# Graph-attention kernel on TensorE: reciprocal and scaling of the probabilities tile by tile

**Profile.** One profiled execution on the slowest core, in us unless ns is written; L12 is line 12 of the kernel. 1 busy time (PEld: TensorE's weight loads), 2 busy tenths in 40 slices (PEclk: granted clock), 3 DMA queues, 4 the chain that ended last, 5 costly groups with the idle time before them and its releaser, 6 DMA issues.

```text
span 2792.6 us, 58709 instructions
## 1 busy us (share of the span) xinstructions
PE 2703.8 (97%) x20992; PEld 2479.6 (89%) x20992; DVE 2348.9 (84%) x8054; ACT 2335.0 (84%) x6156; POOL 1046.8 (37%) x1298
## 2 busy tenths in 40 slices
PE   4899999999999999999999999999999999999986
PEld 3799999999999999999999999999999999999974
DVE  5688888888888888888888888888888888888874
ACT  3688888888888888888888888888888888888873
POOL 2333433433433333333333343343343343343332
PEclk8999999999999999999999999999999999999998
DMA  3000000000000000000000000000000000000000
GB/s 117 1 9 9 16 17 9 16 17 9 16 17 9 16 17 9 16 17 9 16 16 9 17 16 9 16 16 9 17 16 9 16 16 9 16 17 9 5 9 12
DMA packets 24594, 43.34 MB, mean 16 GB/s; under 512 B 3696, under 2 KB 6512, under 8 KB 24304
## 3 DMA queue, kind: packets, MB, share of 16 engines
q1 hardware_dynamic: 24304, 39.60, 4.3%
HBM read 22.81 MB, written 16.78 MB: 14 GB/s over the span
## 4 chain that ended last, share of the span: by engine, by line
PE 94%; DVE 3%; ACT 1%; POOL 1%; issue 1%; DMA 0%; POOLq 0%; SPq 0%; DVEq 0%
PE banks L830 18%; PE banks L824 18%; PE banks L825 17%; PE banks L817 16%; PE banks L842 13%; PE banks L1059 4%; PE banks L1040 4%; PE banks L905 2%; PE banks L1070 1%; PE banks L925 1%; DVE probs L692 0%; DVE probs_t L591 0%; DVE stat L677 0%; DMA probs_t<-in_L_gnn_a_dram 0%; POOL rstd L393 0%
## 5 line engine op out<-in xcount | busy, mean ns | idle before, releaser
L842 PE MATMUL banks<-ident,probs 128*128 128x128 f32 x3072 | 452.0, 277 | 43.0 <-DVE probs L692 31.2
L842 PEld LDWEIGHTS banks<-ident,probs 128*128 128x128 f32 x3072 | 352.1, 141 | 75.9 <-DVE probs L692 29.9
L391 POOL TENSOR_TENSOR var_eps<-mean_var,eps 128x2 f32<-128x2 f32 x256 | 60.7, 237 | 880.8 <-DVE mean_var L680 880.8
L817 PE MATMUL banks<-h_buf,probs_t 128*128 128x256 f32 x1536 | 377.2, 382 | 2.1 <-ACT probs_t L502 2.1
L409 POOL TENSOR_TENSOR hid_low<-hid_t,hid_high 128x512 fp32r<-128x512 f32 x128 | 165.3, 1292 | 455.0 <-ACT hid_high L472 455.0
L817 PEld LDWEIGHTS banks<-h_buf,probs_t 128*128 128x128 f32 x1536 | 273.6, 191 | 30.7 <-ACT probs_t L502 2.9
L824 PE MATMUL banks<-w_full_high,hid_high 128*128 128x258 f32 (+1 forms) x1024 | 268.9, 295 | 9.1 <-DVE w_full_low L598 8.9
L496 ACT ACTIVATE probs<-probs,shift 128x256 f32<-128x256 f32 x512 | 256.8, 510 | 8.4 <-DVE probs L727 0.2
L551 ACT ACTIVATE probs<-probs,top 128x256 f32<-128x256 f32 x512 | 254.3, 501 | 4.6 <-DVE top L777 4.6
L825 PE MATMUL banks<-w_full_low,hid_high 128*128 128x258 f32 (+1 forms) x1024 | 257.5, 283 | 0.0
L727 DVE SCALAR_TENSOR_TENSOR probs<-probs 128x256 f32<-128x256 f32 x512 | 197.9, 419 | 25.7 <-ACT probs L490 20.5
(11 more groups left out here) (170 smaller groups left out, 9386.0 us busy)
## 6 DMA issues: line engine op xcount, KB each, us to landing
out_dram<-y_out SPq DMA_DIRECT2D x64, 256.0 KB, 2.1
x_even<-in_x_dram SPq DMA_DIRECT2D x32, 256.0 KB, 2.8
x_odd<-in_x_dram SPq DMA_DIRECT2D x32, 256.0 KB, 2.9
probs_t<-in_L_gnn_mlp_w_dram SPq DMA_DIRECT2D x2, 512.0 KB, 7.6
probs<-in_L_gnn_W_fc_dram SPq DMA_DIRECT2D x1, 1024.0 KB, 8.9
y_out<-in_L_gnn_W_dram SPq DMA_DIRECT2D x2, 256.0 KB, 5.6
probs_t<-in_L_gnn_a_dram SPq DMA_DIRECT2D x2, 256.0 KB, 6.7
hid_t<-in_L_gnn_a_fc_dram SPq DMA_DIRECT2D x1, 512.0 KB, 9.3
```

The source lines that it names most:

```text
L817: mm = pe.matmul(out, a, b, start=(k == 0), stop=(k == len(lhs) - 1))
L842: tr = pe.transpose(bank[:, b * 2 * P + a * P:b * 2 * P + (a + 1) * P], src[:, a, b * P:(b + 1) * P], ident[:, :])
```

**Timings so far.**

| | us |
|---|---|
| median of 3 runs (2795.61 to 2798.65) | 2795.7 |
| profiled execution, its own time | 2794.54 |
| its span | 2792.6 |

**Reference program.**

```python
h = jnp.matmul(inp, W)
e = leaky_relu(f1[:, :, None] + f2[:, None, :], ALPHA)   # [64, 256, 256]
e = jnp.where(adj[None] > 0, e, NEG_INF)                 # not in the unmasked one
att = jax.nn.softmax(e, axis=2)
h_prime = jnp.einsum('bij,bjf->bif', att, h)
```

**Modification.** In "divide" the scaling of a tile is issued right behind the reciprocal of the same tile, so the order on VectorE is reciprocal 0, scaling 0, reciprocal 1, scaling 1, in place of both reciprocals and then both scalings. The semaphore is raised in that order, so TensorE waits for the second event of four before it turns tile 0 and for the fourth before tile 1; before, these were the third and the fourth. The number of instructions, of waits and of semaphore events is as before.

```diff
@@ VectorE, divide
                 for t in range(T):
                     dve.wait_ge(exps_ready[g], nth(n, 2, 1 + t))
                     dve.reciprocal(inv[s][:, 0, t:t + 1], sums[s][:, 0, t:t + 1]).then_inc(probs_ready[g], 1)
-                for t in range(T):
-                    dve.wait_ge(probs_ready[g], nth(n, 4, 1 + t))
+                    dve.wait_ge(probs_ready[g], nth(n, 4, 1 + 2 * t))
                     dve.tensor_scalar(probs[s][:, 0, t, :], probs[s][:, 0, t, :], inv[s][:, 0, t:t + 1], None,
                                       ALU.mult).then_inc(probs_ready[g], 1)
@@ TensorE, turn_probs
                 for a in range(T):
-                    pe.wait_ge(probs_ready[g], nth(n, 4, 3 + a))
+                    pe.wait_ge(probs_ready[g], nth(n, 4, 2 + 2 * a))
                     tr = turn_tiles(banks[s][g == 3], probs[s][:, 0, :, :], a)
```

**Estimate beforehand.** The prediction took TensorE to bound the kernel where the change acts; 2795.7 us less about 1 us, from filling and draining with VectorE's added time off the path, gave 2794.7 us, range 2790.5 to 2799.

**Effect.** The edit cost 0.56% of the run time.

The changed kernel takes 2812.05 us (median of 4 runs, 2809.56 to 2814.29) against 2795.65 us before (4 runs): ratio 1.0056, 95% interval 1.0039 to 1.0074. It is 16.4 us slower. The profiled execution has a span of 2807.6 us, 15.0 more than before, at the same granted clock (0.989).

What follows compares the result with a forecast made beforehand.

Steps and rivals of the forecast that it cites:

- TensorE bounds the kernel, and there is next to nothing to win in steady work: In the two 600 us stretches TensorE is busy 599.75 us each, so at most 0.25 us of each could be won.
- TensorE hardly waits for the scaling, so an earlier release lands behind its older work: At the divide's transposes, TensorE's wait for scaling is 8.9 us in 4 events; earlier release finds older work still queued.
- The new order costs VectorE about 0.2 us per divide: On VectorE, each scaling following its own reciprocal adds an estimated 0.2 us per divide, over 256 divides in the span.
- These 11 us in 600 stay off the path: Some 55 divides in 600 us add about 11 us to VectorE, absorbed by its 80 us of idle time.
- unless it moves a release that TensorE needs just in time: The exception attached to the claim that VectorE's added time stays off the path; no size given.
- The slower side: VectorE's fixed order delays later releases; TensorE waits 0.1 us per divide, 256 times: some 2821 us. Slower by over 0.2%: chance 0.09.
- A gain of 1 to 2 us while the pipeline fills and drains: Three exposed waits each lose about 0.3 us plus 0.3 to 0.5 us; later filling waits may swallow part.

**Why the prediction was wrong.**

The main cause: scaling each tile right behind its own reciprocal makes attention 0's divide 0.19 us longer on VectorE (0.92 in place of 0.73 us), and that divide stands ahead of the operation that makes `probs_low`, the low part of attention 3's turned probabilities, which TensorE takes 0.05 us after it is made. With attention 3's divide, 0.05 us longer in the same row of work, `probs_low` comes 0.24 us later in each of 64 samples, 15 us; the kernel became 16.4 us slower (2812.05 against 2795.65 us). With the old order put back in attention 0 alone it took 2797.77 us beside 2797.72 us for the kernel before; with it put back in attentions 1 and 2 alone nothing came back (2813.95 us).

- *TensorE bounds the kernel, and there is next to nothing to win in steady work.* Right. It was busy 599.75 of 600 us, and nothing was won there; but an engine that is never idle has nothing to make up a delay with either.
- *TensorE hardly waits for the scaling, so an earlier release lands behind its older work.* Right: those waits are 4 before (8.9 us) and 4 after (7.8 us). With TensorE's waits as before and only VectorE's order new, the kernel took 2810.53 us (ratio 1.0049, interval 1.0034 to 1.0064, where the full change has 1.0056), so the early release of tile 0 neither gives nor takes a measurable time.
- *The new order costs VectorE about 0.2 us per divide.* The size was right for a divide whose exponentials are all there: 0.19 us. A divide that had waited for its second tile's exponentials grew by only 0.05 us, as the wait and the work now overlap; VectorE's waits for them at the reciprocal fell from 18.1 to 2.0 us in all. So the mean was mis-sized: VectorE is busy 5.4 and 5.7 us longer in the two stretches of 600 us, not 11, and 35.8 us longer in all, 0.14 us per divide.
- *These 11 us in 600 stay off the path, as VectorE has 80 us of idle time in them.* This is the step that failed. The free time lies at other places of the sample. Between the low part of attention 3's features (`h_full_low`) and `probs_low` VectorE works 5.45 us with almost no gap, and TensorE stands at the end of it. VectorE can't begin this stretch earlier: ahead of it, it is idle in every sample (0.30 us in the median), waiting for ScalarE, which itself waited for TensorE's matmuls. One operation of 0.33 us put there, into the kernel before with its divides untouched, made it 22.3 us slower, which is 0.33 x 64 and 1 us over; the same operation behind attention 2's divide made no difference (ratio 1.0, 0.9991 to 1.001). So the price of VectorE's time was 1 at one place and 0 at another, and the mean idle time told neither.
- *It stays off the path "unless it moves a release that TensorE needs just in time".* The condition was named, but what stands on VectorE behind each divide was not followed to the next thing that TensorE takes; there, at `probs_low`, it was met. The list of waits doesn't show this: in the kernel before it has only one for `probs_low`. But `probs_low` ended at 1023.10 us and its load began at 1023.15, and this distance is 0.05 us in nearly every sample (at most 0.14); that load was already the thing TensorE stood at. The timelines of the kernel before and, in the last two lines, of the changed kernel show it:

```profile
1022.85 0.19 PEld L825 LDWEIGHTS banks<-probs_high,h_full_low 128*128 128x128 f32 x1
1022.97 0.28 PE L825 MATMUL banks<-probs_high,h_full_low 128*128 128x256 f32 x1
...
1023.15 0.30 PEld L830 LDWEIGHTS banks<-probs_low,h_full_high 128*128 128x128 f32 x2
1023.16 0.50 PE L830 MATMUL banks<-probs_low,h_full_high 128*128 128x256 f32 x2
...
1023.97 0.41 PE L830 MATMUL banks<-probs_low,h_full_high 128*128 128x256 f32 x2
...
1028.02 0.28 PE L824 MATMUL banks<-probs_high,h_full_low 128*128 128x256 f32 x1
...
1028.44 0.50 PE L829 MATMUL banks<-probs_low,h_full_high 128*128 128x256 f32 x2
```

  The loads follow each other every 0.12 us here, this one came 0.30 us behind the last, and the two matmuls on `probs_low` are put down at 0.50 us where the same two take 0.41 a little later. A wait too short for the list of waits hid in a busy time. From the matmul ahead to the first one on `probs_low` it is 0.19 us before and 0.42 after. Added up over the 64 samples, these distances are 12.7 us before and 27.5 after: TensorE loses 14.8 us at this one place, and the profiled execution is 15.0 us longer.
- *The slower side was named: releases behind the divides delayed, 0.1 us of TensorE in each of four divides, 2821 us.* The mechanism was the right one, with another share: 0.24 us once per sample in place of 0.1 us four times, so 15 us and not some 26. It was given too little weight (a chance of 0.09), as the mean free time of VectorE was held against it.
- *A gain of 1 to 2 us while the pipeline fills and drains, from three waits shortened by 0.6 to 0.8 us each.* The sum of these terms is 1.8 to 2.4 us, so the 1 to 2 us already left some out. Part of the gain is there: the waits for the divide fell by 1.1 us (8.9 to 7.8), and from the first reciprocal to the first transpose of scaled probabilities it is 0.97 us before (24.62 to 25.59) and 0.60 after (25.18 to 25.78). From the first transpose of the normalised tiles on it is 8.76 us before (16.83 to 25.59) and 8.55 after (17.23 to 25.78), 0.2 us less. It is lost in 15 us.

Moving attention 1's first finish step (three VectorE operations that update its output) behind `probs_low` in the changed kernel took nearly all of the recorded waits for `probs_low` away, but the kernel took 2865.79 us: VectorE sat 0.83 us per sample waiting for ScalarE's `probs_high`, `q_low` and `h_buf` came later, and TensorE waited for these two for 24.2 and 27.1 us. An order that keeps the new divides and loses nothing was not found, and whether there is one stays open.

**What to carry to other kernels.**

With a fixed order on every engine, a change that adds time to an engine that is "84% busy" has to be priced row by row: find each release that the bounding engine takes behind the added work, and compare the end of its maker with the start of its taker. Here 0.05 us between the two meant that there was no slack, whatever the list of waits said. Where the taker is a weight load, look at the matmuls behind it too, since the load starts ahead of them. Then look at what the maker's row of work starts behind: if that is a wait, idle time elsewhere is of no use to it. Two small operations of which the second needs the first cost more in turn than interleaved with another pair (0.92 against 0.73 us for two pairs whose inputs were there). Where the second pair would otherwise have waited for its input, the new order still took 0.05 us more in steady work; it brought the first tile forward, by 0.37 us at the first divide, and that pays only where something waits for this tile.

**What the runs showed of the hardware.**

- A reciprocal over 128x1 is on record with 0.15 us. An independent one behind it adds 0.07 us (0.22 us for two), a scaling that needs its result starts 0.19 us after its start, so 0.04 us after its end. The Trainium skill's page "Perfetto Trace Analysis", section "DVE / Act Engine Instruction (TENSOR_ADD, Activation, etc)", has the reported end at the acknowledged write and the semaphore's spreading behind it; the 0.04 us in this trace agrees with such a step.
- Busy time of TensorE can hold a wait: 0.50 us for two matmuls that elsewhere take 0.41 us. The same page of the Trainium skill, section "Tensor Engine Instruction (MATMUL, LD_WEIGHTS)", says that the reported end of a matmul is estimated, from the size of the instruction and a delay, and not observed. In this trace the size alone doesn't set the reported time: of two matmuls of equal size, the one behind the late load is put down at 0.39 us (1023.16) and the one behind a load in time at 0.28 us (1023.97).
- The recorded wait of the weight loads (22.5 us, 0.36 us each) is more than the matmuls lost (0.24 us per sample). A load in time starts 0.12 us ahead of its matmul (1022.85 and 1022.97), so it can be late by some of that before the matmul is.
